# Attention steps 0 and 1 ahead of the second batch's preparation, and the causal mask of the transposed scores on GpSimd behind the exponential

**Profiler page.** The page is one execution under the profiler, slowest core; times in us unless marked ns, Lnnn a source line. Parts: engine busy times, 40 slices in busy tenths (PEclk is TensorE's granted clock), DMA queues, the critical chain, the costliest instruction groups (busy, mean ns, idle before and its releaser), DMA issues.

```text
span 195.5 us, 3392 instructions
## 1 busy us (share of the span) xinstructions
PE 166.0 (85%) x1164; PEld 114.5 (59%) x1164; DVE 130.5 (67%) x315; ACT 111.3 (57%) x191; POOL 57.9 (30%) x96
## 2 busy tenths in 40 slices
PE   0497889999999977788889999968998999999950
PEld 0285566556555537476555555636965777777830
DVE  0558697765562365768768785266667977877885
ACT  3733663466766525471256788912938788887700
POOL 7331220100000101101315103111007956567533
PEclk9999999999999996999999999999699999999995
DMA  5995011110000000001104230000003554432201
GB/s 181 329 281 198 8 32 30 30 34 16 0 3 0 3 0 0 0 0 27 35 15 132 66 92 0 3 0 0 3 0 120 151 160 134 136 107 57 55 2 54
DMA packets 12276, 12.20 MB, mean 62 GB/s; under 512 B 1266, under 2 KB 9052, under 8 KB 12260
## 3 DMA queue, kind: packets, MB, share of 16 engines
q1 hardware_dynamic: 10752, 10.26, 18.2%
q10 hardware_dynamic: 1508, 1.73, 2.7%
HBM read 10.34 MB, written 0.28 MB: 54 GB/s over the span
## 4 chain that ended last, share of the span: by engine, by line
PE 48%; DVE 20%; issue 9%; POOL 9%; ACT 9%; DMA 2%; POOLq 0%; DVEq 0%; ACTq 0%
PE OT L1179 7%; PE SA L1127 7%; PE ST L1159 5%; DVE mx L731 5%; POOL wlo L410 3%; PE ST L1150 2%; DMA x<-x_dram 2%; PE PM L1135 2%; PE ST L1349 2%; POOL kres L443 2%; ACT qk L502 2%; PE ST L1413 2%; ACT pt L600 2%; POOL rstd L363 1%; PE SA L1059 1%
## 5 line engine op out<-in xcount | busy, mean ns | idle before, releaser
L731 DVE TENSOR_REDUCE mx<-SA 128x2 f32<-128x512 f32 (+1 forms) x64 | 39.4, 656 | 13.9 <-PE SA L1127 12.8
L491 ACT ACTIVATE pt<-ST 128x1024 f32<-128x1024 f32 x32 | 32.7, 1026 | 10.8 <-PE ST L1159 10.8
L971 DVE TENSOR_TENSOR hlo<-ST,hhi 128x512 fp32r<-128x512 f32 x32 | 21.9, 691 | 7.0 <-ACT ST L664 5.7
L1127 PE MATMUL SA<-kz,qk 128*128 128x512 f32 (+1 forms) x56 | 22.1, 450 | 0.5
L664 ACT ACTIVATE ST<-ST,colp 128x512 f32<-128x512 f32 x32 | 20.0, 656 | 0.6 <-PE ST L1415 0.6
L376 POOL TENSOR_TENSOR mparts<-mx,zeros 128x8 fp32r<-128x8 f32 x16 | 3.4, 212 | 49.3 <-DVE mx L731 49.3
L1179 PE MATMUL OT<-pt,vp 128*32 128x256 f32 x256 | 17.1, 385 | 0.0
L408 POOL TENSOR_TENSOR wlo<-wraw,whi 128x512 fp32r<-128x512 f32 x8 | 10.3, 1291 | 21.5 <-ACT whi L561 21.5
L1413 PE MATMUL ST<-xhi,whi 128*128 128x512 f32 (+1 forms) x36 | 15.1, 419 | 1.9 <-POOL wlo L410 1.3
L663 ACT ACTIVATE hhi<-ST,colp 128x512 fp32r<-128x512 f32 x16 | 11.0, 688 | 7.1 <-PE SA L1424 7.1
L361 POOL TENSOR_SCALAR veps<-mv 128x2 f32<-128x2 f32 x10 | 2.2, 219 | 40.9 <-DVE mv L698 27.8
(11 more groups left out here) (261 smaller groups left out, 356.6 us busy)
## 6 DMA issues: line engine op xcount, KB each, us to landing
wraw<-w_dram SPq DMA_DIRECT2D x16, 256.0 KB, 3.1
qres<-scr_comb SPq DMA_DIRECT2D x8, 256.0 KB, 3.2
kz<-qk SPq DMA_DIRECT2D x56, 24.0 KB
xm<-xmask_dram SPq DMA_DIRECT2D x1, 1024.0 KB, 7.3
cst<-const_dram SPq DMA_DIRECT2D x1, 520.0 KB, 7.1
cx<-ctx_in_dram ACTq DMA_DIRECT2D x1, 512.0 KB, 9.5
rw<-rows_dram ACTq DMA_DIRECT2D x1, 460.0 KB, 8.5
cst<-const_dram ACTq DMA_DIRECT2D x1, 384.0 KB, 7.5
```

The costliest lines, as they stand in the source:

```text
L491: act.activation(pt[:, i % 2, 2 * p:2 * p + 2, :, :].rearrange("p j k q -> p (j k q)"), ST[:, p, :], ACT.Exp, scale=1.0 if a == 1 else flo ...
L731: dve.tensor_reduce(at[:, n, :] if i == 0 else at[:, 2 * pair:2 * pair + 2, q], SA[:, n % 2, :].rearrange("p (j k) -> p j k", j=2)[:, :, 0 ...
L971: dve.tensor_tensor(hlo[:, fb, :], hidden_bank(fb), hhi[:, fb, :].bitcast(F32), ALU.subtract).then_inc(sem("hlo"), 1)
L1127: last = mm(SA[:, n % 2, :].rearrange("p (j k) -> p j k", j=2)[:, :, 0:keys], qk[:, b, g, 0, q * P:(q + 1) * P], kz[:, i % NKZ, 2 * pair:2 ...
```

**Old kernel.**

| | before |
|---|---|
| median of 3 runs | 197.16 us |
| profiled execution: its time, its span | 197.32 us, 195.5 us |
| mean granted TensorE clock | 0.971 of full |
| busy: PE, DVE, ACT, POOL | 85%, 67%, 57%, 30% |
| values of one step to those of the next, attention 1 (chain of waits, 41.20 to 45.38) | 4.18 us |
| the same, attention 2 (106.79 to 110.10) | 3.31 us |
| ACT busy between 41.20 and 45.38, DVE busy | 2.72 us, 2.65 us |
| a copy of 128x256 by ACT (ots, qm) | 0.39 us |
| PE busy of the heads, 22.68 to 42.13 and 89.40 to 107.72 | 18.34 us, 16.11 us |

**Reference program.**

```python
def _L0_attn_ref(x, Wq, Wkv, Wo, bo, ln_g, ln_b):      # attention 1
    ...
    lsim = jnp.einsum('bid,bjd->bij', q_lat, lkv)      # the last 64 queries, all 256 keys
    causal = jnp.triu(jnp.ones((lat, lat), dtype=bool), 1)
    mask = jnp.concatenate([jnp.zeros((lat, CTX), dtype=bool), causal], axis=-1)
    lsim = jnp.where(mask, neg, lsim)
    attn = jax.nn.softmax(lsim, axis=-1)
    out = jnp.einsum('bij,bjd->bid', attn, lkv)
    lsim_ctx = jnp.einsum('bid,bjd->bij', q_ctx, lkv_ctx)   # the first 192 queries and keys
    attn_ctx = jax.nn.softmax(lsim_ctx, axis=-1)
    out_ctx = jnp.einsum('bij,bjd->bid', attn_ctx, lkv_ctx)
    ...
def _attention(x, Wq, bq, Wk, bk, Wv, bv, Wo, bo):     # attention 2, no mask
    ...
    scores = jnp.einsum('bqhd,bkhd->bhqk', q, k) / math.sqrt(dh)
    attn = jax.nn.softmax(scores, axis=-1)
    out = jnp.einsum('bhqk,bkhd->bqhd', attn, v).reshape(b, s, d)
    ...
```

**Patch.** The preparation of the second batch is taken apart: its four spreads go one by one into OT, two ahead of and two inside the loop of steps 2 and 3, and are evacuated by ScalarE alone. The transposes of the context go into steps 4 and 5 of attention 1, the value projection of the second batch into step 4 of attention 2. The loop begins with step 2 in place of step 1; steps 0 and 1 are written out ahead of it. The mask products of the transposed scores are left out in attention 1 but for its last step; GpSimd sets the barred elements of pt to zero behind the exponential instead (affine_select on 64 partitions x 4 heads x 256 queries), and the values wait for that. Two of the four key copies of each step go from DMA to GpSimd. The first scores of attention 2 come ahead of the cross attention's last values. The diff is cut to its core.

```diff
@@ -244,7 +248,7 @@
                 return (SA[:, 0, :], SA[:, 1, :], ST[:, 0, 0:T], ST[:, 1, 0:T])[g]
-            return ST[:, g // 2, (g % 2) * T:(g % 2 + 1) * T]
+            return OT[:, :]
...
@@ -411,24 +412,68 @@
+            def causal(i, last, count):
+                late = pt[LAT:P, i % 2, :, HALVES - 1, :]
+                pool.wait_ge(sem(last), count)
+                pool.wait_ge(sem("exp1"), 2 * i + 2)
+                pool.affine_select(late, late, [[0, GH], [1, SEQ]], ALU.is_ge, 0.0, base=-CTXL, channel_multiplier=-1).then_inc(
+                    sem("causal"), 1)
+                pool.wait_ge(sem("causal"), i + 1)
+            def key_diagonal(a, i, last, count):
+                b, g, u = i // GH, i % GH, i % NKZ
+                pool.wait_ge(sem(last), count)
+                if i >= 1 + NKZ:
+                    pool.wait_ge(sem(f"s{a}"), (i - NKZ + 1) * GH)
+                if a == 2 and i < 1 + NKZ:
+                    pool.wait_ge(sem("s1"), NG * GH)
+                pool.wait_ge(sem(spread_sem(a, b, g)), spread_count(a, b, g))
+                for n, j in enumerate(range(GH // 2, GH)):
+                    rows = slice(j * GROW, j * GROW + PROD)
+                    pool.tensor_copy(kz[rows, u, j, :], qk[rows, b, g, 1, :].bitcast(F32)).then_inc(sem(f"kzp{u}"), 1)
+                    pool.wait_ge(sem(f"kzp{u}"), 2 * kz_uses[a, i] - 1 + n)
             key_gain(0)
             query_low(0)
             key_gain(1)
-            key_values(0)
+            pool.wait_ge(sem("kz_set"), 2)
+            key_diagonal(1, 1, "kgain", 2)
+            key_diagonal(1, 2, "kgain", 2)
+            max_parts(1, 0)
             query_low(1)
-            key_values(1)
-            for i in range(NG):
+            key_diagonal(1, 3, "qlo1", 2)
+            for b in range(B):
+                key_values(b)
+            max_parts(1, 1)
+            causal(0, "mparts1", 2)
+            key_diagonal(1, 4, "mparts1", 2)
+            for i in range(2, NG):
                 max_parts(1, i)
+                if i > 2:
+                    causal(i - 2, "mparts1", i + 1)
+                if i + 3 < NG:
+                    key_diagonal(1, i + 3, "mparts1", i + 1)
+            causal(NG - 2, "mparts1", NG)
             for b in range(B):
                 inv_std("stats1", "rstd1", of_batch(b)[0], b)
             inv_std("statsf", "rstdf", of_batch(0)[0], 0)
+            key_diagonal(2, 1, "rstdf", 2)
+            key_diagonal(2, 2, "rstdf", 2)
             inv_std("statsf", "rstdf", of_batch(1)[0], 1)
             max_parts(2, 0)
-            weights_lo(-2, 0, second=False)
+            key_diagonal(2, 3, "mparts2", 1)
             max_parts(2, 1)
-            weights_lo(-2, 1)
+            key_diagonal(2, 4, "mparts2", 2)
             for i in range(2, NG):
                 max_parts(2, i)
+                if i + 3 < NG:
+                    key_diagonal(2, i + 3, "mparts2", i + 1)
+                if i == 5:
+                    weights_lo(-2, 0, second=False)
+                if i == 6:
+                    weights_lo(-2, 1)
...
@@ -503,21 +548,34 @@
             def attention(a):
+                live_queries(a, 0)
                 if a == 2:
                     features("xn", 1)
+                exponentials(a, 0, 0)
+                if a == 1:
+                    key_high(1)
+                else:
                     high_parts(1)
-                for g in (0, 2):
-                    spread_out(a, 1, g)
-                live_queries(a, 0)
-                for i in range(NG):
+                exponentials(a, 0, 1)
+                spread_out(a, 1, 0)
+                live_queries(a, 1)
+                exponentials(a, 1, 0)
+                spread_out(a, 1, 1)
+                exponentials(a, 1, 1)
+                out_rows(a, 0)
+                live_queries(a, 2)
+                for i in range(2, NG):
+                    if i < GH:
+                        spread_out(a, 1, i)
+                    elif a == 1 and i < GH + B:
+                        context(i - GH)
                     exponentials(a, i, 0)
                     if i < NG - 1:
                         live_queries(a, i + 1)
                     if a == 2 and i == NG - 1:
                         attended(a, 0)
                     exponentials(a, i, 1)
-                    if i > 0:
-                        out_rows(a, i - 1)
+                    out_rows(a, i - 1)
                     if a == 1 and i == NG - 2:
...
@@ -630,13 +690,13 @@
             features("xn", 0)
+            high_parts(0)
             cross_exp(2)
-            high_parts(0)
+            spread_out(2, 0, 0)
             cross_exp(3)
+            spread_out(2, 0, 2)
             cross_evac(2)
-            spread_out(2, 0, 0)
             cross_evac(3)
-            spread_out(2, 0, 2)
             attention(2)
...
@@ -744,28 +804,27 @@
+                maxima(0, heads=range(2))
+                if a == 2:
+                    cross_out(2)
+                    cross_out(3)
+                maxima(0, heads=range(2, GH))
                 if a == 1:
-                    maxima(0, heads=range(2))
                     key_scale(1)
-                    maxima(0, heads=range(2, GH))
-                    maxima(1, heads=range(2))
+                else:
+                    before_plain(1)
+                maxima(1, heads=range(2))
+                if a == 1:
                     key_low(1)
-                    for g in (1, 3):
-                        spread_out(a, 1, g)
                 else:
-                    maxima(0, heads=range(2))
-                    before_plain(1)
-                    maxima(0, heads=range(2, GH))
-                    maxima(1, heads=range(2))
                     low_parts(1)
-                    plain_values(1)
-                    for g in (1, 3):
-                        spread_out(a, 1, g)
                 maxima(1, heads=range(2, GH))
                 for i in range(2, NG):
                     maxima(i, heads=range(2))
                     if a == 1 and i - 2 < NBLK:
                         free_keys(i - 2)
+                    if a == 2 and i == GH + 2:
+                        plain_values(1)
                     maxima(i, heads=range(2, GH))
...
@@ -935,13 +996,11 @@
             cross_max(2)
-            cross_max(3)
             dve.wait_ge(sem("colp"), 1)
             low_parts(0)
             plain_values(0)
+            cross_max(3)
             spread_out(2, 0, 1)
-            cross_out(2)
-            cross_out(3)
             spread_out(2, 0, 3)
...
@@ -1121,7 +1180,8 @@
                     if n == 0:
-                        pe.wait_ge(sem(f"kz{i % NKZ}"), 64 * kz_uses[a, i])
+                        pe.wait_ge(sem(f"kz{i % NKZ}"), 32 * kz_uses[a, i])
+                        pe.wait_ge(sem(f"kzp{i % NKZ}"), 2 * kz_uses[a, i])
                     keys = CTXL if a == 1 and q == 0 else SEQ
...
@@ -1145,7 +1205,7 @@
                         pe.wait_ge(sem(f"exp{a}"), i * 2 + p - 1)
-                    if a == 1:
+                    if a == 1 and i == NG - 1:
                         for jj in range(2):
...
@@ -1158,7 +1218,7 @@
                                   qk[rows, b, g, 1, kb * P:(kb + 1) * P], qm[rows, i % 2, :],
-                                  start=a == 2, stop=True, skip_group_check=a == 1)
+                                  start=(a, i) != (1, NG - 1), stop=True, skip_group_check=(a, i) == (1, NG - 1))
                     if kb == HALVES - 1:
...
@@ -1172,6 +1232,8 @@
                         pe.wait_ge(sem(f"exp{a}"), 2 * i + 2)
+                        if a == 1 and i < NG - 1:
+                            pe.wait_ge(sem("causal"), i + 1)
                         pe.wait_ge(sem(f"vp{a}"), i // GH + 1)
...
@@ -1200,63 +1262,79 @@
                     scores_half(1, q)
-                if a == 1:
-                    context_T(0)
-                    idle_work(8)
-                    scores(0, 2)
-                    pe.wait_ge(sem("cxT"), 1)
-                    context_T(1)
-                    scores(0, 3)
-                    idle_work(12)
-                    pe.wait_ge(sem("cxT"), 2)
-                    keys_T(1)
-                    idle_work(4)
-                else:
-                    idle_work(20, OT)
-                    plain_features(1)
-                    scores(0, 2)
-                    scores(0, 3)
-                    idle_work(3, OT)
-                    plain_keys(1)
+                if a == 2:
+                    cross_T(3)
+                    cross_values(2)
+                    cross_values(3)
+                idle_work(6)
+                scores(0, 2)
+                scores(0, 3)
+                idle_work(8)
                 scores(1, 0)
                 scores(1, 1)
+                idle_work(4)
+                max_T(0)
                 if a == 2:
-                    idle_work(4)
-                    plain_queries(1)
-                    plain_values(1)
-                max_T(0)
```

(111 more changed lines are left out.)

1 line of the change is left out of this document (removed).

**Forecast.** It took handovers in both attentions' heads and, behind them, TensorE's steps (4.17 and 3.31 us) to bound the kernel: 197.2 - 3.7 - 3.8 - 0.5 + 1.9 = 191.1 us. Predicted 191.0 us, range 187.5 to 195.5.

**Outcome.** Run time went down by 1.4%.

| | before | after |
|---|---|---|
| median, all 20 runs | 197.27 us (196.09 to 199.34) | 195.83 us (193.21 to 202.11) |
| ratio after/before | | 0.9863 (95%: 0.983 to 0.9897) |
| profiled execution: its time, its span | 197.32 us, 195.5 us | 196.59 us, 194.6 us |
| mean granted TensorE clock | 0.971 | 0.954 |

By this ratio the kernel is 1.4% faster, about 2.7 us; 6.1 us, to 191.0 us, was forecast. The ratio compares only runs within 1.5% of the fastest of each kernel, 11 of 20 after and 19 of 20 before. Over all runs the medians lie 1.4 us apart. The time of the changed kernel follows TensorE's granted clock, from 193.2 and 193.4 us at a mean of 0.99 to 201.6 to 201.8 us at 0.93. At 0.99 the kernel before took 196.2 us, so at equal clock the gain is about 2.9 us.

What follows compares the result with a forecast made beforehand.

Steps and rivals of the forecast that it cites:

- 7.5 us from the order of the heads: Heads of both attentions: the new order saves 3.7 us in attention 1 and 3.8 us in attention 2.
- a mask whose 1.1 us a step ScalarE would take back but for 0.5 us: Attention 1: without mask products TensorE saves some 1.1 us a step; steps 2 to 5 gain nothing, the tail about 0.5.
- the heads shrink to VectorE's stream of work and 1.7 us of handovers: Heads: VectorE's reductions are the longest stream; attention 1 takes 14 plus 1.7 us, 15.7; attention 2's head ends near 104.
- 194.8 us, for half of the heads' gain drowned in serial waits: Slower case, heads of both attentions: serial waits eat half the gain, giving 194.8 us; no chance of its own given.
- ScalarE's ring of 4.25 us: Loop steps: ScalarE's output-row copy, spread, its evacuation, exponential, live queries, exponential take 4.25 us; attention 1's steps 2-5 gain nothing.
- attention 2's steps 2 and 3 lose 0.95 us each, 1.9 us: Loop of attention 2: with spreads inside, ScalarE's copies and exponentials lengthen steps 2 and 3 by 0.95 us each, 1.9 together.
- GpSimd has room: Step of 4.2 us: GpSimd's maximum parts 0.5, key copies 1 and mask an estimated 1.5 us fit.

**Why the prediction was wrong: the mask makes the gain and the new order gives part of it back.**

The direction was right, the size was not: 191.0 us forecast, about 194.6 us by the ratio.

**The main cause.** The whole gain is the mask's. By "the order" is meant here all the rest of the change, which was not taken apart further. The kernel before with nothing but the causal mask moved to GpSimd runs at 0.975 of its time, 4.9 us less, and beats the whole change (0.9863, 2.7 us less). The new order with the mask left on TensorE runs at 1.031, 6 us slower than the kernel before. So the order costs about 2.2 us on top of the mask. The forecast had it the other way round: 7.5 us from the order of the heads, and a mask whose 1.1 us a step ScalarE would take back but for 0.5 us. With the mask alone a step of attention 1 fell from 4.18 to 3.19 us: the mask products were gone from TensorE, and eight transposed scores ran side by side in 0.52 us. The two parts do not add up (4.9 us less and 6 us more would make 1.1 us more, and 2.7 us less was measured): in the new order the mask is worth 8.7 us. In the last step of attention 1's loop, at full clock, it is worth 0.95 us there, about as in the old order (0.99 us). Where the rest comes from is open: the profile with the mask products put back ran at half clock from 25 to 69 us.

The account by stretch, in us, each against the kernel before (its length in brackets), from profiles with full clock between the first scores and the last values of each attention:

| stretch | forecast | changed kernel | mask alone |
|---|---|---|---|
| up to the first scores | 0 | +0.1 | +0.7 |
| head of attention 1 (19.45) | -3.7 | -2.6 | -0.9 |
| steps 2 to 5 of attention 1 (15.70) | 0 | -1.0 | -3.9 |
| its last steps (8.97) | -0.5 | -0.8 | -0.8 |
| last values to first scores of attention 2 (22.60) | about -2 | -3.3 | +0.1 |
| head of attention 2 (18.32) | about -1.8 | +1.6 | 0.0 |
| steps 2 to 5 of attention 2 (12.25) | +1.9 | +1.9 | +0.3 |
| its last steps (7.30) | 0 | 0.0 | 0.0 |
| behind it, to the end (68.23) | 0 | +0.8 | 0.0 |
| sum | -6.1 | -3.3 | -4.6 |

A head is counted from the first score product to the scores of step 4, steps 2 to 5 from there to the start of the values of step 4, and the last steps to the start of the values of step 7. The +0.3 us with the mask alone holds a wait of TensorE of 0.26 us for a key copy by DMA. Three entries hold some clock. The +0.7 us with the mask alone goes with a half-clock stretch from 19 to 23 us. About 1 us of the -3.3 is a half-clock stretch at 75 to 79 us that the changed kernel's profile lacks (19.3 us without such a stretch, 20.3 us in a profile of it with the two scores issued early, which has one). And the +0.8 at the end goes with 6.8 us of half clock, 129.9 to 136.7 us, in place of about 3.4 us. With the clock taken out of it the order loses 1.2 us in attention 2 (2.3 gained ahead, 1.6 and 1.9 lost in it) and, against the mask alone, 1.2 us between first scores and last values of attention 1 (39.75 against 38.50), together 2.4 us, near the 2.2 us of the ratios.

**Failed: the heads shrink to VectorE's stream of work and 1.7 us of handovers.** The forecast took that stream for the longest of a head, and added 1.7 us of waiting to it. The work was sized well in attention 1: 13.6 us measured, 14 forecast with its start. In attention 2 it was 13.6 us against 14.9. The term that failed is the waiting. VectorE was idle in 3.2 us of the first head and in 6.3 us of the second, where it had idled 3.8 us before the change. It waited 1.24 and 0.95 us for scores ahead of the third maxima of steps 2 and 3 of attention 1, 1.75 and 1.06 us ahead of those of attention 2, and there 2.48 us more for ScalarE's part of the second batch's operands. Head and start together gave 4.4 us instead of 7.5. In attention 2 the earlier start (3.3 us, about 1 of it clock) was spent again in the head and in the steps (1.6 and 1.9 us): the transposes and values of the cross attention did not go away, they moved behind the first scores. What precisely strings the head together is not settled: issuing the next pair of scores earlier only moved VectorE's gap to the next step, and left the head of attention 2 at 19.86 us against 19.87. TensorE was busy in 14.8 of the 16.8 us and in 17.9 of the 19.9 us, 4.9 us of it in idle products in either head. Whether these stand in the way of the scores was not tried. The forecast had also named 194.8 us, for half of the heads' gain drowned in serial waits. The time came near that, and waits did take it, but the steps and the end of the kernel moved it as well, as the table shows.

**Failed in its reason: ScalarE's ring of 4.25 us sets the steps, so those of attention 1 gain nothing.** The steps of attention 1 last 3.90 to 4.00 us, and TensorE works in 3.75 to 3.85 of them, ScalarE in 3.07 to 3.25. TensorE bounds them nearly as before, and they gain 1.0 us in all. Off comes about 1.0 us (the four mask products 0.6, and the transposed scores side by side 0.4), on comes 0.7 us for the spread or the context's transposes with a short wait for OT. With the mask alone a step takes 3.19 us. Letting VectorE evacuate the two spreads of the loop left the step of attention 1 at 3.92 against 3.90 us. So products that stood in the head, where TensorE also ran idle products, were moved into the loop, where TensorE had no time to spare.

**Right in size by luck: attention 2's steps 2 and 3 lose 0.95 us each, 1.9 us.** The sum is 1.92 us, but steps 2 and 3 lost only 0.57 and 0.59 us. Step 4, which received the second batch's value projection, lost 0.75 us (4.07 against 3.32 us), and the forecast had nothing for it. ScalarE's ring, the chain of copies and exponentials that was to set these steps, had a part: with VectorE evacuating the two spreads, TensorE's wait of 0.24 us for ScalarE's copy was gone in steps 3 and 4, and they took 3.58 and 3.67 us, 0.7 us less together, with TensorE busy throughout. The other 1.2 us are mainly TensorE's added products.

**Right: GpSimd has room.** The select takes 1.06 us, under the estimated 1.5, and GpSimd works in at most 2.3 of the 3.9 us of a step that was measured.

**Not foreseen: the clock.** At a mean granted clock of 0.99 the changed kernel took 193.2 and 193.4 us, the kernel before 196.2 us. The 20 runs of the changed kernel spread over 8.9 us and go with the clock; those of before spread over 3.3 us. More idle products in the heads did not narrow that (193.7 to 201.3 us). What makes the clock fall more often was not found. At equal clock the changed kernel still gains only 2.9 us, so the clock does not explain the missing gain.

**What to carry to other kernels.**

Ask of every product that is moved which engine is full where it goes: filler in front of a stage says that TensorE has room there, a step with TensorE busy throughout says that it has none. Rate each half of a combined change by itself; here the small half alone was the better kernel. A mask put on behind the exponential by an idle engine pays twice where its products also kept small tiles from running side by side; here that was 0.6 and 0.4 us a step.

**What the runs showed of the hardware that was not expected.**

- TensorE's granted clock fell to half at 23.0 us in one profile of the changed kernel and stayed at full in another, though the program is the same. TensorE had been busy in 7.3 and 7.7 of the 9.7 us before. It stood at 0.50, or 1.2 GHz, for 6.6 us, and at full, or 2.4 GHz, before and after. The Trainium skill ("TensorE: Matmul & The Clock Gate", Part 1: The HAM clock gate) gives two states, 1.2 and 2.4 GHz; the windows of this one-core kernel agree, 0.50 and 1.00 with mixed values only where a window holds both.
- The half clock lasted 44 us on end in a profile of the kernel with the mask back on TensorE, with TensorE busy in 43.0 of them.
- A select on 64 partitions x 1024 elements takes GpSimd 1.06 us. A two-operand subtraction on 128 x 512 takes it 1.29 us.
